# Causal attention on one core: a written-out order for each engine, seven PSUM banks dealt singly, one weighting block per step, six probability slots

**Trace summary.** The page is one execution under the profiler, slowest core; times in us unless marked ns, Lnnn a source line. Parts: engine busy times, 40 slices in busy tenths (PEclk is TensorE's granted clock), DMA queues, the critical chain, the costliest instruction groups (busy, mean ns, idle before and its releaser), DMA issues. The chain is left out here.

```text
span 5233.7 us, 99917 instructions
## 1 busy us (share of the span) xinstructions
PE 4816.1 (92%) x35808; PEld 3106.5 (59%) x35808; DVE 3696.0 (71%) x7557; ACT 3021.4 (58%) x6873; POOL 1338.9 (26%) x1844
## 2 busy tenths in 40 slices
PE   8599999999999999679999999997699999999986
PEld 7333333343433333267777777775477777777766
DVE  7477776776777777377777777773677777777746
ACT  3156666666666666445666666563366665656642
POOL 3111111111111111143333333330333333333300
PEclk9689888887979798789999999998799999999998
DMA  8623322222222232100000000000100000000007
GB/s 308 180 33 44 48 39 34 35 34 34 35 34 34 34 41 28 65 5 13 14 13 13 13 13 13 13 13 34 33 13 13 13 14 13 17 13 13 13 5 264
DMA packets 175716, 214.72 MB, mean 41 GB/s; under 512 B 75836, under 2 KB 126996, under 8 KB 169108
## 3 DMA queue, kind: packets, MB, share of 16 engines
q1 hardware_dynamic: 175252, 208.56, 17.5%
HBM read 124.05 MB, written 83.89 MB: 40 GB/s over the span
## 5 line engine op out<-in xcount | busy, mean ns | idle before, releaser
L595 ACT ACTIVATE a_pt<-a_ring 128x512 f32<-128x512 f32 (+3 forms) x2560 | 1209.9, 534 | 640.0 <-PE a_ring L678 623.2
L630 DVE TENSOR_REDUCE a_mx<-a_ring 128x2 f32<-128x1024 f32 (+3 forms) x1120 | 1180.2, 1068 | 463.8 <-PE a_ring L691 275.3
L720 PE MATMUL a_ot<-a_pt,a_vt 128*32 128x256 f32 (+2 forms) x8704 | 790.6, 438 | 4.4 <-issue 3.8
L691 PE MATMUL a_ring<-a_ks,a_qs 48*128 48x512 f32 (+3 forms) x2560 | 575.3, 445 | 134.4 <-DMA a_v_in<-v_d 51.4
L678 PE MATMUL a_ring<-a_qs,a_ks 49*128 49x512 f32 (+3 forms) x2560 | 637.6, 497 | 47.9 <-DMA a_qs<-a_ntb 19.2
L970 POOL TENSOR_TENSOR l_rn<-l_ssm,l_half 128x8 f32<-128x8 f32 x256 | 431.8, 1687 | 951.1 <-DVE l_ssm L1252 951.1
L678 PEld LDWEIGHTS a_ring<-a_qs,a_ks 49*128 49x128 f32 x2560 | 263.6, 201 | 558.5 <-issue 196.8
L572 POOL TENSOR_TENSOR a_gate<-a_gate 128x1 f32<-128x1 f32 x512 | 98.8, 193 | 1659.9 <-ACT a_pt L595 1655.1
L1071 ACT ACTIVATE l_pr<-l_pr,l_negm 128x256 f32<-128x256 f32 (+1 forms) x1024 | 500.7, 493 | 6.5 <-DVE l_negm L1304 6.1
L977 POOL TENSOR_TENSOR l_work<-l_work,l_rot 128x512 f32<-128x512 f32 x256 | 357.0, 1396 | 396.2 <-DVE l_work L1260 396.2
L1079 ACT ACTIVATE l_pts<-l_banks 128x512 f32<-128x512 f32 (+1 forms) x512 | 296.9, 580 | 271.7 <-PE l_banks L1581 210.0
(11 more groups left out here) (173 smaller groups left out, 9254.8 us busy)
## 6 DMA issues: line engine op xcount, KB each, us to landing
qk_d<-p_parts SPq DMA_DIRECT2D x16, 2048.0 KB, 10.1
a_qs<-qk_d SPq DMA_DIRECT2D x96, 256.0 KB, 8.9
a_ks<-qk_d SPq DMA_DIRECT2D x96, 256.0 KB, 18.9
x_d<-l_dx SPq DMA_DIRECT2D x32, 512.0 KB, 2.8
l_xt<-x_d SPq DMA_DIRECT2D x24, 513.0 KB, 3.9
p_x_in<-x SPq DMA_DIRECT2D x16, 512.0 KB, 8.6
x_d<-p_xt SPq DMA_DIRECT2D x16, 512.0 KB, 4.8
v_d<-p_vt SPq DMA_DIRECT2D x16, 512.0 KB, 10.4
```

The costliest lines, as they stand in the source:

```text
L595: act.activation(pt[:, s % NPT, j, q0:CHUNK], bank("step", k, f)[:, q0:CHUNK], ACT.Exp).then_inc(exp_done.sem, 1)
L630: r = dve.tensor_reduce(mx[:, pr, :, t, kc], ring[:, a:b + 1, 0:w], AX.X, ALU.max)
L691: mm = pe.matmul(bank("unit", n, f)[:, 0:w], qs[rows, v, pr, q0:q0 + P], ks[rows, v, pr, kc * CHUNK:kc * CHUNK + w], start=True, stop=kc < c)
L720: mm = pe.matmul(ot[j * VW:(j + 1) * VW, a:b], vt[:, v, kt, j], pt[:, s % NPT, j, a:b], start=kt == 0, stop=kt == TPC * (c + 1) - 1)
```

**Starting point.**

| | us |
|---|---|
| median of 3 runs | 5206.05 (5197.93 to 5218.7) |
| the profiled execution: time, span | 5235.67, 5233.7 |
| first and last weighting matmul (L720) start, from the span's start | 284.6, 2184.7 |
| busy over the span: PE, DVE, ACT, POOL | 4816.1, 3696.0, 3021.4, 1338.9 |
| granted TensorE clock, mean over the span | 0.915 |

**Computes.**

```python
q, k, v = proj(Wq, bq), proj(Wk, bk), proj(Wv, bv)      # (4, 16, 2048, 16)
scores = jnp.einsum('bhqd,bhkd->bhqk', qc, k) * scale
scores = jnp.where(causal_mask[None, None], -jnp.inf, scores)
m = jnp.max(scores, axis=-1, keepdims=True)
p = jax.nn.softmax(scores - m, axis=-1)
oc = jnp.einsum('bhqk,bhkd->bhqd', p, v)
```

**Patch.** Each engine's order within a group is written out as a list, where numbers outside 0 to 79 (for units and slots) mean the group before or behind. Banks of `ring` are dealt one at a time in the order in which TensorE uses them, so that a transpose takes one bank and not two. A step's probabilities are weighted in one block of up to 512 queries, where there were two of up to 256. The slots of `pt` go from four to six and are counted on through the groups; the weighting stands some four steps behind its exponentials, where it was two. A wait for banks takes one semaphore value for each producer. No arithmetic is changed.

```diff
-        NPT = 4
-        LAG = 2
+        NPT = 6
         NB = 7
...
-        slot_at = middles([CHUNK - first_column(*steps[k // NPAIR]) + 96 for k in range(SLOTS)])
...
-        unit_slot = next(s for s in (slots_of_units(a / 80) for a in range(80)) if in_time(s))
-        weigh_slot = [NPAIR * LAG + k for k in range(SLOTS)]
-        raw_slot = [NPAIR * (last_step[c] + LAG) + 1 for c in range(CPB)]
-        out_slot = [raw_slot[c] + 3 for c in range(CPB)]
-        row_slot = [unit_slot[last_unit[c]] + 3 for c in range(CPB)]
-        load_slot = [6 - SLOTS]
-        widen_slot = [46 - SLOTS]
...
-        def pair_of(r):
-            return sorted((2 * r % NB, (2 * r + 1) % NB))
-
-        def bank(kind, j, f=0):
-            return ring[:, pair_of(turn_of[kind, j])[f]]
-
...
+        counts = dict(step=SLOTS, unit=UNITS, weigh=STEPS, row_out=CPB, out=CPB, raw_out=CPB, row_copy=CPB, load=1,
+                      widen=1)
+
+        def program(events, around):
+
+
+            for g in range(-1, NG + 2):
+                def do(step, n):
+                    n += g * counts[step]
+                    if 0 <= n < NG * counts[step]:
+                        events[step](*divmod(n, counts[step]))
+
+                around(do)
+
+        def tensor_order(do):
+            do("step", 0); do("unit", 47); do("weigh", -4); do("step", 1); do("unit", 48); do("step", 2)
+            do("unit", 49); do("weigh", -3); do("step", 3); do("unit", 50); do("step", 4); do("step", 5)
+            do("weigh", -2); do("weigh", -1); do("step", 6); do("step", 7); do("unit", 51); do("unit", 52)
+            do("step", 8); do("unit", 53); do("weigh", 0); do("step", 9); do("unit", 54); do("weigh", 1)
+            do("step", 10); do("unit", 55); do("step", 11); do("unit", 56); do("weigh", 2); do("row_out", 2)
+            do("unit", 57); do("step", 12); do("step", 13); do("out", -1); do("unit", 58); do("weigh", 3)
+            do("step", 14); do("unit", 59); do("step", 15); do("unit", 60); do("weigh", 4); do("unit", 61)
...
+            do("step", 75); do("weigh", 34); do("unit", 125); do("step", 76); do("step", 77); do("weigh", 35)
+            do("step", 78); do("step", 79); do("unit", 126); do("row_out", 5)
+
+        held = [None] * NB
+        bank_of, held_before = {}, {}
+
+        def deal(kind):
+
+            def to(g, n):
+                for f in range(2 if kind in ("step", "unit") else 1):
+                    b = len(bank_of) % NB
+                    bank_of[kind, g, n, f], held_before[kind, g, n, f] = b, held[b]
+                    held[b] = kind, g, n, f
+
+            return to
+
+        program(dict(step=deal("step"), unit=deal("unit"), row_out=deal("row_out"), out=deal("out"),
+                     weigh=lambda g, n: None), tensor_order)
+
+        def bank(kind, g, n, f=0):
+            return ring[:, bank_of[kind, g, n, f]]
+
+        def wait_for_banks(eng, kind, g, n):
+
+            until = {}
+            for f in range(2 if kind in ("step", "unit") else 1):
+                if held_before[kind, g, n, f]:
+                    before, at, m, e = held_before[kind, g, n, f]
+                    if before == "step":
+                        until["exp"] = max(until.get("exp", 0), exp_done.at(at, 2 * m + e + 1))
+                    elif before == "unit":
+                        until["mm"] = max(until.get("mm", 0), mm_used.at(at, m + 1))
+                    elif before == "row_out":
+                        until["row"] = ntb_ready.at(at, m + 1)
+                    else:
+                        until["out"] = otok_ready.at(at, m + 1)
+            if "exp" in until:
+                eng.wait_ge(exp_done.sem, until["exp"])
...
+                tile = pt[:, (g * STEPS + s) % NPT, 2 * piece:2 * piece + 2, q0:q0 + P]
...
+            def step(g, k):
+                s, piece = divmod(k, NPAIR)
+                q0 = first_column(*steps[s])
+                if piece == 0:
+                    act.wait_ge(pv_done.sem, pv_done.at(g, s - NPT + 1))
+                for f in range(2):
+                    act.wait_ge(st_done.sem, st_done.at(g, 2 * k + f + 1))
+                    act.activation(pt[:, (g * STEPS + s) % NPT, 2 * piece + f, q0:CHUNK],
+                                   bank("step", g, k, f)[:, q0:CHUNK], ACT.Exp).then_inc(exp_done.sem, 1)
+
...
+            def around(do):
+                do("step", 0); do("row_copy", 1)
+                for n in range(1, 8):
+                    do("step", n)
+                do("raw_out", -1)
+                for n in range(8, 12):
+                    do("step", n)
+                do("row_copy", 2); do("step", 12); do("step", 13); do("raw_out", 0)
...
-                def weigh(d, k):
-                    G, v = g + d, (u + d) % NSLOT
-                    s, piece = divmod(k, NPAIR)
-                    c, kt = steps[s]
-                    q0 = first_column(c, kt)
-                    halves = [(max(q0, a), a + CHUNK // 2) for a in (0, CHUNK // 2)]
-                    now = halves[piece:piece + 1] if kt else [(0, CHUNK)] if piece else []
-                    if s == 0 and piece:
-                        pe.wait_ge(v_ready.sem, v_ready.at(G))
-                    if kt == 0 and piece:
-                        pe.wait_ge(os_ready.sem, os_ready.at(G, c))
-                    if now and kt >= TPC * c:
-                        pe.wait_ge(masked.sem, masked.at(G, 2 * kt + 2))
-                    elif now:
-                        pe.wait_ge(exp_done.sem, exp_done.at(G, GH * (s + 1)))
-                    for a, b in now:
-                        for j in range(GH):
-                            if a < b:
-                                mm = pe.matmul(ot[j * VW:(j + 1) * VW, a:b], vt[:, v, kt, j],
-                                               pt[:, s % NPT, j, a:b],
-                                               start=kt == 0, stop=kt == TPC * (c + 1) - 1)
-                    if piece:
-                        mm.then_inc(pv_done.sem, 1)
-
...
+            def weigh(G, s):
+                v = G % NSLOT
+                c, kt = steps[s]
+                q0 = first_column(c, kt)
+                if s == 0:
+                    pe.wait_ge(v_ready.sem, v_ready.at(G))
+                if kt == 0:
+                    pe.wait_ge(os_ready.sem, os_ready.at(G, c))
+                if kt >= TPC * c:
+                    pe.wait_ge(masked.sem, masked.at(G, 2 * kt + 2))
+                else:
+                    pe.wait_ge(exp_done.sem, exp_done.at(G, GH * (s + 1)))
+                for j in range(GH):
+                    mm = pe.matmul(ot[j * VW:(j + 1) * VW, q0:CHUNK], vt[:, v, kt, j],
+                                   pt[:, (G * STEPS + s) % NPT, j, q0:CHUNK],
+                                   start=kt == 0, stop=kt == TPC * (c + 1) - 1)
+                mm.then_inc(pv_done.sem, 1)
+
```

More of the change, by code:

```diff
@@ L465, in wait_for_pair @@
[L465 to L486, removed]
@@ new lines, in bank @@
+        def bank(kind, g, n, f=0):
[15 more added lines that the diff above has]
+                eng.wait_ge(exp_done.sem, until["exp"])
+            if "mm" in until:
+                eng.wait_ge(mm_used.sem, until["mm"])
+            if "row" in until:
+                eng.wait_ge(ntb_ready.sem, until["row"])
+            if "out" in until:
+                eng.wait_ge(otok_ready.sem, until["out"])
@@ L542, in _, with load @@
-            groups(sp, run)
+            def load(G, _):
+                v, b, hg = G % NSLOT, G // NGROUP, G % NGROUP
+                sp.wait_ge(pv_done.sem, pv_done.at(G - NSLOT))
+                for dst, pick, o in ((qs, STACK_Q, 0), (ks, STACK_K, NGROUP)):
+                    for j, s in enumerate(pick):
+                        for f in range(2):
+                            row = f * HALF + j * A_HD
+                            sp.dma_start(dst[row:row + A_HD, v].bitcast(F32), parts_v[s, f, :, hg + o, :, b])\
+                              .then_inc(loaded[v].sem, 16)
+                sp.dma_start(v_in[:, v], v_v[:, b, hg]).then_inc(loaded[v].sem, 16)
@@ new lines, in row_out, with out @@
+            def row_out(G, c):
+                sp.wait_ge(ntb_ready.sem, ntb_ready.at(G, c + 1))
+                for j in range(GH):
+                    row = j % 2 * HALF + SROWS
+                    sp.dma_start(qs[row:row + 1, G % NSLOT, j // 2, c * CHUNK:(c + 1) * CHUNK].bitcast(F32),
+                                 ntb[j * TPC:(j + 1) * TPC, c].bitcast(F32)).then_inc(m_stored[c].sem, 16)
+            def out(G, c):
+                sp.wait_ge(otok_ready.sem, otok_ready.at(G, c + 1))
+                sp.dma_start(o_v[:, G // NGROUP, G % NGROUP, c],
+                             otok[:, c % 2].rearrange("p t h d -> p t (h d)")).then_inc(o_stored[c % 2].sem, 16)
@@ L543, in _ @@
+            def around(do):
+                do("row_out", 1); do("load", 1); do("row_out", 2); do("out", -1); do("out", 0); do("row_out", 3)
+                do("row_out", 4); do("out", 1); do("out", 2)
```

(154 more changed lines are left out.)

188 lines of the change are left out of this document (42 added, 146 removed).

**Outcome.** Faster: a run takes 2.7% less time than it did.

The changed kernel takes 5067.7 us (5057.22 to 5074.07, 4 runs) against 5203.58 us for the kernel before: a ratio of 0.9732, with a 95% interval of 0.9706 to 0.9759, or 136 us less. The profiled execution took 5057.22 us, with a span of 5055.2. The two profiled executions are thus 178 us apart (5235.67 and 5057.22), and not 136 as the medians are, so differences between their traces can come out too large by some 40 us in all.

A forecast was written before the change was run, and what follows sets the result against it. The prediction took TensorE to bound the attention. Blocks (45 us), gaps (50) and clock (60) summed to 155 us off 5,206, giving 5,050 us, with a range of 4,900 to 5,220.

The forecast's parts named there:

- the stages around the attention: Outside the attention: the other stages are untouched, so the sum is over some 1,900 us of attention.
- ScalarE was no floor: In the attention: ScalarE does not hinder the gain, since its exponentials take 1,209.9 us busy.
- TensorE sets the time in the attention: In the attention: TensorE is the bound, busy 471.58 of 500 us, against VectorE 361.41 and ScalarE 323.01.
- The blocks: Weighting in the attention: joining two blocks saves an estimated 0.085 us at full clock, 448 times; 45 us counted.
- The gaps: TensorE's idle time in the attention, some 108 us: weighting four steps behind with six slots removes about half, 50 us.
- The clock: TensorE in the attention: near 600 us run at 1.2 GHz, 300 us are at stake, a fifth counted, 60 us.
- The step behind the 60: TensorE's clock in the attention: it falls behind stretches with gaps, so fewer gaps should mean fewer falls; 60 us.
- The way to the slower side: In the attention: 512-column blocks delay scores, TensorE waits more, clock low for 45%; 5,285 us; chance of slower 0.16.

**Why the prediction was right in the time and wrong in its terms.**

The forecast was 5,050 us, 155 us off the time before; 5067.7 us was measured, 136 off. The direction was right, and the stages around the attention did not move (between the two profiled executions the span fell by 178.5 us, the stretch from the first to the last weighting matmul by 172). ScalarE was no floor: its busy time in that stretch is 1216 us of 1728. That the sum came so near was luck: the gaps went the other way by more than the forecast had put on them, and a clock term some three times as large as forecast made up for it.

That TensorE sets the time in the attention was right only in part. With the joined block alone in the kernel before it was 124 us less busy, and the time stayed the same (a ratio of 1.0026): its gaps grew by 133 us.

**The cause.** What made the kernel faster is, by elimination, the written-out order together with the banks dealt singly. With all the other pieces put into the old order (one block, weighting four steps behind, six slots, and the load behind the row of maxima), the kernel took 5187.08 us, a ratio of 0.9926; the whole change gives 0.9732. Two banks for each transpose, put back into the changed kernel, cost 45 us (5112.27 us; 33 by the ratios). In a variant of it that takes 4930.87 us, with the row of maxima sent ahead of the load (see the gaps), weighting at one fixed distance in place of the list's places cost 115 us (5045.47 us). How the rest is shared between the places of the units, those of the steps and the wait for banks by producer was not tried, nor the order with the old blocks and the old distance.

**The blocks: forecast 45 us, nothing seen alone, not measured in the new order.** The forecast took the 0.17 us that joining two blocks saves at half clock, halved it for full clock, and counted it as if TensorE's time were the kernel's. The size was too small: at full clock one block of 256 columns holds TensorE 0.57 us in the kernel before and one of 512 holds it 1.00 us in the changed one, so joining saves 0.14 us, an estimated 63 us for the 448 pairs. And in the old order none of it was won, as the gaps took it up (the ratio of 1.0026). In the new order its worth is not known: with two blocks put back, one right behind the other, the changed kernel took 5069.42 us, the same, but two such blocks hold TensorE 1.00 us as well. The same edit cost the 4930.87 us variant 57 us (4988.06 us), by a lower clock and by stalls for which the profile names no cause (23 us in 1,300).

**The gaps: forecast 50 us less, measured 63 us more.** This step failed. TensorE's gaps in the attention went from 119 to 183 us, where weighting four steps behind was to halve them. The forecast did not look at SyncE's queue. The next group's load is issued in it only when the group before last is wholly weighted, and the row of maxima of the third chunk, which TensorE needs for that chunk's first step, comes behind that load: four transfers of 2 KB took 19.75 us to be issued, against 2.42 with no load ahead, and TensorE stood still for them 98.4 us in 13 groups, 7.6 us in each (a hole). Weighting four steps behind alone, in the kernel before, made it 1.1% slower, with that wait up from 11.5 to 50.5 us in 1,300. With the row computed earlier and sent ahead of the load, the changed kernel takes 4930.87 us, a ratio of 0.9435 to the kernel before: the hole and the low clock behind it cost 137 us, as much as the change gained.

**The clock: forecast 60 us, an estimated 172 measured.** The mean clock of the attention rose from 0.86 to 0.95. Busy time times what is missing to 1.0 is an estimate of what the low clock takes: 1781 x 0.14 = 249 us before and 1546 x 0.05 = 77 us after. The 172 us are somewhat high, since the profiled execution of the kernel before was 32 us slower than its median and that of the changed kernel 10 us faster. The step behind the 60, fewer gaps and so fewer falls, was not borne out either: the gaps grew and the clock rose. Waits of TensorE other than for the row of maxima did become fewer, 192 before and 109 after in the stretch from 500 to 1800 us. But with the joined block alone there were 356, and the clock of the attention rose all the same, from 0.86 to 0.91. What keeps the clock up in the changed kernel is not shown.

This sum is an account, not a cause: with the joined block alone the clock rose and the kernel was no faster. By the same account TensorE's work at full clock, busy time times clock, fell from 1532 to 1469 us. That is as much as the estimated 63 us of the joined blocks, but with the joined block alone in the old order it is 1508, so where all of it comes from stays open.

The way to the slower side that was named was a block of 512 that delays the scores and a clock that is low for 45% of the attention. It did not come: the clock was low for some 10%. Its first half shows in the old order, where the joined block brought 133 us more of gaps.

**What to carry to other kernels.**

Look at the order of the DMA queue whenever work moves: a small transfer that an engine will soon need, issued behind a bulk load, waits for the load, and an engine that stands still there may pay again in a low clock; make its data early, and issue it first (137 us of 5067.7 here). Where several engines share a ring of PSUM banks, a saving on the busiest engine can go wholly into waits (124 us here), so look at its gaps and not only at its busy time. When you put a piece of a change back as a test, see in the trace that it puts the cost back too: two blocks right behind each other held TensorE no longer than the joined one. Count every bank that a small user blocks: eight of 336 in a group cost 45 us in one kernel and 82 us in another.

**What the runs showed of the hardware that was not expected.**

TensorE's clock does not follow the busy share of a stretch alone. In the kernel before, 8.83 busy of 10 us came ahead of 0.5, 8.53 of 10 at another place left it at 1.0, and at a third a wait of 0.39 us was directly followed by matmuls at half clock. What tells these apart was not settled.

Between two kernels a higher clock need not shorten the time: with two blocks at a mean of 0.86 the attention of the old order took 1900 us, with one block at 0.91 it took 1908. Within one kernel the two do go together: 45 executions of the kernel before, run beside the variants, ranged from 5191.08 us at a mean clock over the span of 0.926 to 5281.91 us at 0.904.

Two weighting blocks of 256 columns right behind each other hold TensorE 1.00 us at full clock, as long as one block of 512; with other matmuls between them they hold it 0.57 us each.
